# A graph-attention kernel on one core: ScalarE writes the raw edges of the second tile of a pair into PSUM, and four matmul groups change their place in TensorE's queue

## Chip, cores and metric

One Trainium2 chip, one core. The metric is the time of one execution on the device in microseconds, the median of three runs.

## What is computed

Two graph layers over N = 4096 nodes with F = 128 features and a dense 4096 x 4096 adjacency matrix of which some 0.4% of the entries are edges. Layer 0 is an attention layer with H = 8 heads, layer 1 a softmax over the edges of a node. Cut to what matters:

```python
h = (x @ W.T).reshape(n, 8, 16)
attn = a_src[:, None, :] + a_dst[None, :, :] + adj[:, :, None] * edge_W[:, 0] + edge_b
attn = where(adj > 0, attn, -inf)            # 4096 x 4096 x 8
attn = where(attn >= 0, attn, 0.2 * attn)
attn = softmax(attn, axis=1)
y = layernorm(einsum('ijh,jhd->ihd', attn, h).reshape(n, 128) @ fuse_W.T + fuse_b) * ln_g + ln_b
x = layernorm(x + relu(y))
# layer 1
logits = where(adj != 0, adj * (x @ H_v)[None, :], min)
x = layernorm(x + softmax(logits, axis=1) @ x)
```

## The kernel before

Layer 0 takes most of the time (from about 28 to 1370 us of the span). It goes over 4 blocks `ib` of 1024 target nodes, and in each over 32 tiles of 128 source nodes, two tiles at a time: a **pair** `kp`. The kernel has 64 pairs. A pair has 16 **slots** `s`; slot s does head h = s // 2 of tile q = s % 2. One slot is

- on TensorE `next_head` (L543): two bf16 matmuls that add to the PSUM tile `z_ps[:, q]` (two banks for each q) what turns the logits of the previous head into those of this one, so that over the 16 slots `z_ps[:, 0]` and `z_ps[:, 1]` go through the 8 heads;
- on VectorE L1017: one operation over 128 x 1024 elements which reads `z_ps[:, q]`, takes the maximum with a column and subtracts one of the two 1024-column halves of `vals[:, r + q]`, and writes `weights[:, q, h]`. `vals` holds, for each tile, "no edge" minus the edge in its first half and five times the absolute value of that in its second;
- on ScalarE L729: the exponential of `weights[:, q, h]` in place;
- on TensorE `gather` (L551): for a group g of four heads and a tile q, the products of the weights with `h_tile`. The work of a pair is 16 gathers, 8 for each g, numbered n = 0 to 7; one gather is four matmuls of 256 columns on four 32-column strips of the array, and the trace lists each fp32 matmul twice (8 rows for a gather). The second half (g = 1) of a pair's gathers is done in the slots of the next pair.

At the start of a pair the logits have to begin with the raw edges. `raw_edges` (L533) writes 4 times the adjacency tile into `z_ps[:, q]` with six bf16 matmuls: the tile is split by GpSimd into an upper part, a rest and a lower part of the rest (L447, L449), and each part is multiplied by 4 times the identity. It is done in slot 0 for q = 0 and in slot 1 for q = 1, ahead of `next_head`. In every slot TensorE waits until the VectorE operation two slots back is finished (that is the one that read the same half of `z_ps`).

The places of the gathers are written out by hand:

```python
LATE = {s: (s - 1,) for s in range(1, 9)}      # g = 1 of the pair before: gather s - 1 in slot s
EARLY = {9: (0,), 10: (1,), 11: (2,), 12: (3,), 13: (4, 5), 14: (6, 7)}   # g = 0 of this pair
```

The other preparations for the next pair are spread over the engines: VectorE's `no_edges` (L912, two operations in slot 0) writes "no edge" marks into the second half of `vals`; GpSimd's `prepare` subtracts the edge (L442, twice), splits the edges (L447, L449, twice) and scales `h_tile` (`hidden`, L454, L456, twice; each waits for a gather that last read that half of `h_tile`, through `agg_mm[1]`); ScalarE's `both_signs` (L704, after slots 10 and 12) makes the second half of `vals` as the absolute value of five times the first. `adj_in` is a ring of four tiles (`AHEAD`); SyncE reloads a tile (`adj_tiles`) when `neg_ready` and `adj_mm` say that its readers are done. ScalarE's `leave` copies the finished sums of a block out of PSUM in slots 2 and 9 of the next block's first pair.

Of the kernel before, what the change touches and what calls it, by code (L numbers as in the profile page):

```python
# [12 lines left out]
P = 128  # L13
N = 4096
F = 128
H = 8
# [48 lines left out]
LATE = {s: (s - 1,) for s in range(1, 9)}  # L65
# [3 lines left out]
def gnn_kernel(nc, xT, x, adjT, wT, w, attn, edge, edge_col, fuse, rows, pick, ident, out):  # L69
# [5 lines left out]
    with ExitStack() as ctx:  # L75
# [48 lines left out]
        rest = sb("rest", [P, 2, IB])  # L124
# [26 lines left out]
        q_range = sb("q_range", [P, 4])  # L151
        q_check = sb("q_check", [P, CH])
# [46 lines left out]
        d_rows_mm = sem("d_rows_mm")  # L199
        d_diag_ready = sem("d_diag_ready")  # L200
# [8 lines left out]
        parts_ready = sem("parts_ready")  # L209
        id_ready = sem("id_ready")  # L210
# [94 lines left out]
        def _(sp):  # L305
# [123 lines left out]
        def _(pool):  # L429

            pool.sem_inc(agg_n_ready, NG)
            nc.gpsimd.memset(h_tile[:, :, :, :], 0.0).then_inc(zeroed, 1)
            nc.gpsimd.memset(src_cols[:, :], 0.0).then_inc(zeroed, 1)
            nc.gpsimd.memset(hx_tile[:, :], 0.0).then_inc(zeroed, 1)
            pool.wait_ge(zeroed, 3)
# [54 lines left out]
            pool.wait_ge(v_ready, 1)  # L490
# [7 lines left out]
        def _(pe):  # L498
# [28 lines left out]
            def largest_d():  # L527

                pe.wait_ge(zeroed, 5)
                pe.wait_ge(d_diag_ready, 1)  # L530
                nc.tensor.matmul(ps[:, 0, 0:H], ones[:, :], top_diag[:, :], start=True, stop=True).then_inc(d_top_mm, 1)

            def raw_edges(kp, m, q, r):  # L533

                pe.wait_ge(adj_arrived[r], m * 16 + 16)
                pe.wait_ge(parts_ready, kp * 2 + q + 1)
                for n, part in enumerate((upper(adj_in[:, r, :]), upper(rest[:, q, :]), lower(rest[:, q, :]))):
                    for b in range(NH):
                        last = nc.tensor.matmul(z_ps[:, q, b, :], id_4[:, :], part[:, b * HALF:(b + 1) * HALF], start=n == 0, stop=n == 2,  # L539
                                                skip_group_check=True)  # L540
                last.then_inc(adj_mm, 1)
# [24 lines left out]
            def pair(ib, kp, m, r, start=False, second=False, stop=False, previous=True):  # L566

                for s in range(SLOTS):
                    h, q = s // 2, s % 2
                    pe.wait_ge(score_ready, kp * SLOTS + s + 1)  # L570
                    if h == 0:
                        raw_edges(kp, m, q, r + q)
                    next_head(ib, q, h)
                    if s == 1 and start and not previous:
                        pe.wait_ge(d_max_ready, 1)
                        nc.tensor.matmul(ps[0:H, 1, 0:P], d_max[:, :], ident_sb[:, :], start=True, stop=True).then_inc(d_rows_mm, 1)
                    if s == 3 and start and not previous:
                        largest_d()
                    if s == 1 and second:
                        pe.wait_ge(agg_ready[1], ib * NH)  # L580
# [50 lines left out]
            def largest_score(m):  # L631

                pe.wait_ge(score_max_ready, m + 1)
                nc.tensor.matmul(ps[0:1, 4, 0:P], score_top[:, 0:1], ident_sb[:, :], start=True, stop=True).then_inc(score_rows_mm, 1)
                pe.wait_ge(score_top_ready, m + 1)
                nc.tensor.matmul(ps[:, 5, 0:1], ones[0:1, :], score_top[0:1, 1:2], start=True, stop=True).then_inc(score_top_mm, 1)
# [56 lines left out]
        def _(act):  # L693
            act.wait_ge(zeroed, 4)
# [10 lines left out]

            for i in range(NT // HT):
# [9 lines left out]
            for r in range(2):  # L716
                both_signs(r, r)
# [7 lines left out]
            def pair(ib, kp, r, previous=False, first=False):  # L725
# [15 lines left out]
            def block_weights(ib, previous):  # L741
                kp = ib * PAIRS
                pair(ib, kp, 0, previous, not previous)
                pair(ib, kp + 1, 2)
                with act.Fori(1, PAIRS // 2) as jj:
                    pair(ib, kp + jj * 2, 0)
                    pair(ib, kp + jj * 2 + 1, 2)

            block_weights(0, False)
            with act.Fori(1, NB) as ib:  # L750
                block_weights(ib, True)
# [33 lines left out]
            act.wait_ge(parts_ready, STEPS + 2)  # L785
# [106 lines left out]
        def _(dve):  # L892
# [22 lines left out]
            dve.wait_ge(zeroed, 3)  # L915
# [482 lines left out]
```

## Time and profile before

| | |
|---|---|
| median of 3 runs | 1674.24 us (1673.19 to 1674.6) |
| the profiled execution's own time | 1673.11 us |
| its span, first to last instruction | 1671.3 us |
| busy: VectorE | 1548.8 us (93%) |
| busy: ScalarE | 1491.7 us (89%) |
| busy: TensorE matmuls | 1417.2 us (85%) |
| busy: GpSimd | 896.9 us (54%) |

The profile is one execution. Busy shares are means over the whole span, over stages with different limits; the order of single instructions at a place that repeats tells more. Times in the rows are microseconds from the start of the span. PE is the matmul part of TensorE and PEld its weight loads, DVE is VectorE, ACT ScalarE, POOL GpSimd. In a timeline a row begins with start and duration; rows of equal instructions are merged and the count stands behind an x; in brackets stands the idle time of the engine ahead of the row and what ended it. Consecutive instructions of an engine overlap a little, so that the distance of their starts is shorter than the duration of one.

### The profile page before, as it was taken

To read this page: it belongs to the slowest core of one execution; us is meant where nothing else is said; L and a number is where in the kernel's file an instruction comes from. 1 tells how busy PE (TensorE), PEld (TensorE's weight loads), DVE (VectorE), ACT (ScalarE), POOL (GpSimd) and SP (SyncE) were. 2 spreads that over 40 slices of the span, in tenths; PEclk is the share of its full clock that TensorE was granted. 3 is DMA by queue.
4 is the path that set the end of the run, shared out by engine and by line. 5 is a ranking of instruction groups with operands and counts; after the bars stand their busy time and mean duration, and the time that the engine had idled before them with its cause. 6 is when DMAs were issued, how large, how long until landed. Compare 5 with 4: busy or idle time off the path is not lost.

```text
span 1671.3 us, 37801 instructions
## 1 busy us (share of the span) xinstructions
PE 1417.2 (85%) x13278; PEld 603.4 (36%) x13278; DVE 1548.8 (93%) x1583; ACT 1491.7 (89%) x1552; POOL 896.9 (54%) x663
## 2 busy tenths in 40 slices
PE   5888888888888888888888888888888886899997
PEld 3222222222222222222222222222222235899997
DVE  6899999999999999999999999999999999777775
ACT  4899999999999999999999999999999996778874
POOL 1666666666666667666666676666666742000000
PEclk8899999999999999999999999999999998899999
DMA  5111111111111211111112111111121103888774
GB/s 175 41 53 49 52 51 50 54 54 52 53 49 51 77 50 51 51 52 52 50 51 76 50 50 51 52 52 50 51 75 50 51 27 108 299 272 318 273 273 144
DMA packets 50528, 148.04 MB, mean 89 GB/s; under 512 B 6784, under 2 KB 15488, under 8 KB 50464
## 3 DMA queue, kind: packets, MB, share of 16 engines
q1 hardware_dynamic: 50464, 147.17, 27.1%
q8 instruction: 42, 0.69, 0.2%
q14 instruction: 22, 0.18, 0.0%
HBM read 144.13 MB, written 2.62 MB: 88 GB/s over the span
## 4 chain that ended last, share of the span: by engine, by line
PE 37%; DVE 37%; issue 22%; DVEq 2%; ACT 0%; POOL 0%; DMA 0%; SPq 0%; POOLq 0%; ACTq 0%
DVE big L1017 34%; PE ps L675 14%; PE ps L539 11%; PE ps L546 5%; PE ps L560 5%; DVEq L1015 2%; PE ps L612 1%; PE ps L510 0%; DVE big L1205 0%; DVE fifth L1237 0%; DVEq L1017 0%; DMA big<-xT 0%; DVE big L1208 0%; DVE y_sum L1211 0%; POOL fifth L442 0%
## 5 line engine op out<-in xcount | busy, mean ns | idle before, releaser
L1017 DVE SCALAR_TENSOR_TENSOR big<-ps,low_d,fifth 128x1024 f32<-128x1024 f32 x1024 | 1232.4, 1276 | 33.0 <-PE ps L546 32.5
L729 ACT ACTIVATE big<-big,w_exp 128x1024 f32<-128x1024 f32 x1024 | 1151.9, 1144 | 80.2 <-DVE big L1017 52.7
L560 PE MATMUL ps<-big,h_tile 128*32 128x256 f32 x8192 | 629.7, 391 | 3.6 <-POOL h_tile L456 3.6
L546 PE MATMUL ps<-q_rows,pick_sb 24*128 24x512 bf16 x2048 | 399.6, 387 | 164.7 <-DVE big L1017 162.5
L442 POOL TENSOR_TENSOR fifth<-fifth,adj_in 128x1024 f32<-128x1024 f32 x128 | 325.7, 2565 | 387.7 <-DVE fifth L912 352.2
L546 PEld LDWEIGHTS ps<-q_rows,pick_sb 24*128 24x128 bf16 x2048 | 96.2, 91 | 639.5 <-DVE big L1017 554.5
L560 PEld LDWEIGHTS ps<-big,h_tile 128*32 128x32 f32 x8192 | 175.6, 108 | 230.3 <-issue 190.0
L449 POOL TENSOR_TENSOR rest<-rest 128x1024 bf16<-128x1024 f32 x128 | 242.9, 1898 | 10.0
L447 POOL TENSOR_TENSOR rest<-adj_in 128x1024 f32<-128x1024 f32 x128 | 242.3, 1893 | 0.0
L675 PE MATMUL ps<-fifth,big 128*128 (+1 forms) x2048 | 230.4, 276 | 5.5 <-DVE big L1298 5.5
L675 PEld LDWEIGHTS ps<-fifth,big 128*128 128x128 f32 x2048 | 230.2, 193 | 5.6 <-DVE big L1298 5.6
L1298 DVE SCALAR_TENSOR_TENSOR big<-agg,big 128x1024 f32<-128x1024 f32 x128 | 150.8, 1221 | 51.5 <-ACT big L867 51.5
L867 ACT ACTIVATE big<-agg,stat 128x1024 f32<-128x1024 f32 x128 | 154.7, 1237 | 44.2 <-PE ps L675 42.8
L704 ACT ACTIVATE fifth<-fifth 128x1024 f32<-128x1024 f32 x130 | 135.5, 1042 | 2.3 <-DVE fifth L954 2.3
L539 PE MATMUL ps<-rest,id 128*128 128x512 bf16 x512 | 137.1, 389 | 0.0
L539 PE MATMUL ps<-adj_in,id 128*128 128x512 bf16 x256 | 80.3, 394 | 44.5 <-DVE big L1017 39.5
L454 POOL TENSOR_TENSOR h_tile<-hid,f_all 128x128 f32 (+1 forms) x128 | 51.5, 402 | 80.0 <-PE ps L560 80.0
L912 DVE TENSOR_SCALAR fifth<-adj_in 128x1024 f32<-128x1024 f32 x130 | 83.4, 682 | 5.6 <-DMA adj_in<-adjT 5.2
L539 PEld LDWEIGHTS ps<-rest,id 128*128 128x128 bf16 x512 | 49.2, 96 | 67.2 <-issue 1.3
L539 PEld LDWEIGHTS ps<-adj_in,id 128*128 128x128 bf16 x256 | 14.6, 97 | 77.7 <-issue 66.6
L612 PE MATMUL ps<-fuse_c,agg 128*128 128x256 f32 x128 | 32.0, 413 | 7.8 <-DVE agg L1245 5.4
L493 POOL TENSOR_TENSOR big<-big,rows_sb 128x512 f32<-128x512 f32 x8 | 10.1, 1267 | 44.1 <-DVE big L1208 26.2
(141 smaller groups left out, 289.3 us busy)
## 6 DMA issues: line engine op xcount, KB each, us to landing
adj_in<-adjT SPq DMA_DIRECT2D x128, 512.0 KB, 4.0
agg<-adjT SPq DMA_DIRECT2D x128, 512.0 KB, 5.2
z_wide<-z_inv_rows SPq DMA_DIRECT2D x32, 128.0 KB, 4.6
big<-xT SPq DMA_DIRECT2D x4, 512.0 KB, 5.5
adj_in<-x SPq DMA_DIRECT2D x4, 512.0 KB, 4.3
out<-big SPq DMA_DIRECT2D x8, 256.0 KB, 6.1
big<-pick SPq DMA_DIRECT2D x1, 512.0 KB, 8.0
q_rows<-big SPq DMA_DIRECT2D x24, 16.0 KB
```

What stands on the lines that cost most here:

```text
L442: nc.gpsimd.tensor_tensor(vals[:, r, 0:IB], vals[:, r, IB:2 * IB], adj_in[:, r, :], ALU.subtract).then_inc(neg_ready, 1)
L447: nc.gpsimd.tensor_tensor(rest[:, q, :], adj_in[:, r, :], upper(adj_in[:, r, :]), ALU.subtract).then_inc(rest_ready, 1)
L449: nc.gpsimd.tensor_tensor(lower(rest[:, q, :]), rest[:, q, :], upper(rest[:, q, :]), ALU.subtract).then_inc(parts_ready, 1)
L539: last = nc.tensor.matmul(z_ps[:, q, b, :], id_4[:, :], part[:, b * HALF:(b + 1) * HALF], start=n == 0, stop=n == 2, skip_group_check=True)
L546: last = nc.tensor.matmul(z_ps[:, q, b, :], pick_sb[b * HP:b * HP + QT, h, :], q_rows[b * HP:b * HP + QT, ib * IB + b * HALF:ib * IB + (b ...
L560: last = nc.tensor.matmul(acc[c * HP:(c + 1) * HP, g, b, half * QUART:(half + 1) * QUART], h_tile[:, q, g * HG + c, :], weights[:, q, g * ...
L675: last = nc.tensor.matmul(sums1(s, t), e_all[:, q % ES, t * P:(t + 1) * P], fifth[:, bass.ds(jt * XW, F + 1)], start=start and t % 2 == 0, ...
L704: nc.scalar.activation(vals[:, r, IB:2 * IB], vals[:, r, 0:IB], ACT.Abs, scale=1.0 / ALPHA).then_inc(abs_ready, 1)
L729: nc.scalar.activation(weights[:, q, h, :], weights[:, q, h, :], ACT.Exp, scale=w_exp[:, h:h + 1]).then_inc(weight_ready, 1)
L867: nc.scalar.activation(e_all[:, q % ES, :], ring[:, q, :], ACT.Exp, scale=stat[:, 4, bass.ds(jt, 1)], bias=stat[:, 5, 0:1]).then_inc(e_raw, 1)
L1017: nc.vector.scalar_tensor_tensor(out=weights[:, q, h, :], in0=z_ps[:, q, :, :].rearrange("p b n -> p (b n)"), scalar=low_d[:, bass.ds((jt ...
L1298: nc.vector.scalar_tensor_tensor(out=e_all[:, q % ES, :], in0=ring[:, q, :], scalar=0.0, in1=e_all[:, q % ES, :], op0=ALU.not_equal, op1=A ...
```

## The change

The raw edges of the second tile (q = 1) no longer go through TensorE. ScalarE writes 4 times the fp32 tile into `z_ps[:, 1]` (`raw_b`, one activation of 128 x 1024), after it has seen slot 15 of the pair before finished and ahead of that slot's exponential. TensorE waits for `raw_copied` in slot 1. GpSimd therefore splits only one tile of a pair. ScalarE's `both_signs` is done for one tile of the pair, after slot 11; for the other GpSimd makes the second half of `vals` itself: `fives` = 5 times the edges, later added to the "no edge" marks; VectorE waits for `signs_b_ready` in slot 1. The gathers n = 0 to 3 of the old pair (g = 1), which had stood behind `next_head` in slots 1 to 4, now stand together in slot 1 ahead of its `next_head`; slots 2 to 4 have no gather. SyncE's reload of an odd tile waits for `raw_copied` in place of `adj_mm`. The order in GpSimd's `prepare` is new. Ahead of the first pair, VectorE no longer splits the second tile. Some semaphores are merged, and ScalarE's loops are written out for the last block so that the last pair has no `raw_b`.

```diff
-LATE = {s: (s - 1,) for s in range(1, 9)}
+LATE = {s: (s - 1,) for s in range(5, 9)}
...
-                    sp.wait_ge(adj_mm, kk * AHEAD + r + 1)
+                    sp.wait_ge((adj_mm, raw_copied)[r % 2], kk * AHEAD + r + 1)
...
             def prepare(kp, jj, r):
 
-                for q in range(2):
-                    no_edge_minus(kp * 2 + 2 + q, (r + 2 + q) % AHEAD)
-                adj_parts(kp * 2 + 2, (r + 2) % AHEAD, 0)
-                for q in range(2):
-                    hidden(kp * 2 + q, jj * 2 + q, q)
-                adj_parts(kp * 2 + 3, (r + 3) % AHEAD, 1)
+                nxt = (r + 2) % AHEAD
+                no_edge_minus(kp * 2 + 2, nxt)
+                pool.wait_ge(no_edge_ready, kp * 2 + 4)
+                pool.wait_ge(signs_b_ready, kp + 1)
+                nc.gpsimd.tensor_tensor(fives[:, :], adj_in[:, nxt + 1, :], five_col[:, 0:1].to_broadcast([P, IB]), ALU.mult).then_inc(fives_ready, 1)
+                no_edge_minus(kp * 2 + 3, nxt + 1)
+                hidden(kp * 2, jj * 2, 0)
+                pool.wait_ge(adj_mm, AHEAD + kp * 2 + 2)
+                nc.gpsimd.tensor_tensor(rest[:, :], adj_in[:, nxt, :], upper(adj_in[:, nxt, :]), ALU.subtract).then_inc(rest_ready, 1)
+                hidden(kp * 2 + 1, jj * 2 + 1, 1)
+                pool.wait_ge(rest_ready, kp + 2)
+                nc.gpsimd.tensor_tensor(lower(rest[:, :]), rest[:, :], upper(rest[:, :]), ALU.subtract).then_inc(parts_ready, 1)
+                pool.wait_ge(fives_ready, kp + 1)
+                nc.gpsimd.tensor_tensor(vals[:, nxt + 1, IB:2 * IB], vals[:, nxt + 1, IB:2 * IB], fives[:, :], ALU.add).then_inc(signs_b_ready, 1)
...
                     pe.wait_ge(score_ready, kp * SLOTS + s + 1)
-                    if h == 0:
-                        raw_edges(kp, m, q, r + q)
+                    if s == 0:
+                        raw_edges(kp, m, r)
+                    if s == 1:
+                        if second:
+                            pe.wait_ge(agg_ready[1], ib * NH)
+                        if previous or not start:
+                            for n in range(4):
+                                gather(kp - 1, 1, n, second, start)
+                        pe.wait_ge(raw_copied, AHEAD + kp * 2 + 2)
                     next_head(ib, q, h)
...
+            def raw_b(m, r):
+
+                act.wait_ge(adj_arrived[r], m * 16 + 16)
+                nc.scalar.activation(z_ps[:, 1, :, :].rearrange("p b n -> p (b n)"), adj_in[:, r, :], ACT.Identity, scale=4.0).then_inc(raw_copied, 2)
...
                     act.wait_ge(score_ready, SC0 + kp * SLOTS + s + 1)
+                    if s == SLOTS - 1 and not last:
+                        raw_b(m + (r + 2) // AHEAD, (r + 3) % AHEAD)
                     nc.scalar.activation(weights[:, q, h, :], weights[:, q, h, :], ACT.Exp, scale=w_exp[:, h:h + 1]).then_inc(weight_ready, 1)
...
-                    if s in (10, 12):
-                        q = (s - 10) // 2
-                        both_signs(kp * 2 + 2 + q, (r + 2 + q) % AHEAD)
+                    if s == 11:
+                        both_signs(kp * 2 + 2, (r + 2) % AHEAD)
...
-                    if h == 0:
-                        dve.wait_ge(abs_ready, k + 1)
+                    if first and h == 0:
+                        dve.wait_ge(abs_ready, q + 1)
+                    elif s == 0:
+                        dve.wait_ge(abs_ready, kp + 2)
+                    elif s == 1:
+                        dve.wait_ge(signs_b_ready, kp + 1)
```

## Rows read from the trace of the kernel before

**Rows 1.** The page: busy time by engine, and the costliest group of instructions.

```profile
PE 1417.2 (85%) x13278; PEld 603.4 (36%) x13278; DVE 1548.8 (93%) x1583; ACT 1491.7 (89%) x1552; POOL 896.9 (54%) x663
...
L1017 DVE SCALAR_TENSOR_TENSOR big<-ps,low_d,fifth 128x1024 f32<-128x1024 f32 x1024 | 1232.4, 1276 | 33.0 <-PE ps L546 32.5
```

**Rows 2.** Waits of VectorE, 58 to 1370 us: sum in us, times, longest.

```profile
DVE big L1017 <- PE ps L546: 27.0, 60, 0.8
```

**Rows 3.** Timeline of all engines, VectorE's rows from one pair to the next.

```profile
499.79 16.77 DVE L1017 SCALAR_TENSOR_TENSOR big<-ps,low_d,fifth 128x1024 f32<-128x1024 f32 x14
...
516.48 1.28 DVE L912 TENSOR_SCALAR fifth<-adj_in 128x1024 f32<-128x1024 f32 x2
...
517.68 1.28 DVE L1017 SCALAR_TENSOR_TENSOR big<-ps,low_d,fifth 128x1024 f32<-128x1024 f32 x1
...
519.40 17.97 DVE L1017 SCALAR_TENSOR_TENSOR big<-ps,low_d,fifth 128x1024 f32<-128x1024 f32 x15 [0.44 <-PE ps L546]
```

**Rows 4.** Timeline of TensorE's matmuls over the same change of pairs.

```profile
515.51 0.62 PE L539 MATMUL ps<-adj_in,id 128*128 128x512 bf16 x2 [0.62 <-DVE big L1017]
515.97 1.06 PE L539 MATMUL ps<-rest,id 128*128 128x512 bf16 x4
516.96 0.39 PE L546 MATMUL ps<-q_rows,pick_sb 24*128 24x512 bf16 x2
517.28 0.62 PE L539 MATMUL ps<-adj_in,id 128*128 128x512 bf16 x2
517.75 1.06 PE L539 MATMUL ps<-rest,id 128*128 128x512 bf16 x4
518.74 0.39 PE L546 MATMUL ps<-q_rows,pick_sb 24*128 24x512 bf16 x2
519.06 0.64 PE L560 MATMUL ps<-big,h_tile 128*32 128x256 f32 x8
```

**Rows 5.** Timeline of TensorE behind layer 0's slots: eight gathers in a row.

```profile
1379.28 3.66 PE L560 MATMUL ps<-big,h_tile 128*32 128x256 f32 x64
```

**Rows 6.** Timeline of ScalarE: slots 1 to 12 of one pair, and a copy from PSUM.

```profile
499.91 11.87 ACT L729 ACTIVATE big<-big,w_exp 128x1024 f32<-128x1024 f32 x10 [0.62 <-DVE big L1017]
511.69 1.04 ACT L704 ACTIVATE fifth<-fifth 128x1024 f32<-128x1024 f32 x1
512.64 2.18 ACT L729 ACTIVATE big<-big,w_exp 128x1024 f32<-128x1024 f32 x2
...
1372.65 1.04 ACT L723 COPY agg<-ps 128x512 f32<-128x512 f32 x2
```

**Rows 7.** Timeline of GpSimd: first and last of a pair's eight rows.

```profile
517.24 5.10 POOL L442 TENSOR_TENSOR fifth<-fifth,adj_in 128x1024 f32<-128x1024 f32 x2 [5.72 <-DVE fifth L912]
...
530.43 1.90 POOL L449 TENSOR_TENSOR rest<-rest 128x1024 bf16<-128x1024 f32 x1
```

**Rows 8.** Timeline of the first pair: VectorE and GpSimd.

```profile
31.19 0.28 DVE L983 TENSOR_REDUCE d_top<-ps 8x1 f32<-8x128 f32 x1 [0.96 <-PE ps L576]
...
37.27 4.68 POOL L442 TENSOR_TENSOR fifth<-fifth,adj_in 128x1024 f32<-128x1024 f32 x2 [35.52 <-ACT f_all L732]
...
46.08 0.20 POOL L456 COPY h_tile<-f_all 128x8 f32 x1
...
48.20 1.28 DVE L1017 SCALAR_TENSOR_TENSOR big<-ps,low_d,fifth 128x1024 f32<-128x1024 f32 x1 [3.63 <-PE ps L546]
...
49.75 1.28 DVE L1017 SCALAR_TENSOR_TENSOR big<-ps,low_d,fifth 128x1024 f32<-128x1024 f32 x1 [0.27 <-PE ps L546]
...
57.33 1.28 DVE L1017 SCALAR_TENSOR_TENSOR big<-ps,low_d,fifth 128x1024 f32<-128x1024 f32 x1 [0.80 <-PE ps L546]
```

**Rows 9.** Stretches of the first pair: length, each engine's busy us (count), granted clock.

```profile
32.00:34.00 2.00, 0.00 (x0) 0.00 (x0) 1.93 (x4) 0.00 (x0) 0.00 (x0) 1.00 0.13 25
34.00:36.00 2.00, 0.90 (x6) 0.52 (x6) 1.97 (x4) 1.68 (x2) 0.00 (x0) 1.00 0.50 115
36.00:38.00 2.00, 0.52 (x2) 0.10 (x2) 2.00 (x3) 1.47 (x3) 0.73 (x1) 0.53 0.97 330
```

More of the change, by code:

```diff
@@ L209, in gnn_kernel @@
         parts_ready = sem("parts_ready")
+        raw_copied = sem("raw_copied")
+        fives_ready = sem("fives_ready")
+        signs_b_ready = sem("signs_b_ready")
         id_ready = sem("id_ready")
@@ L527, in largest_d, with raw_edges @@
             def largest_d():
-                pe.wait_ge(zeroed, 5)
-                pe.wait_ge(d_diag_ready, 1)
+                pe.wait_ge(zeroed, 6)
+                pe.wait_ge(d_max_ready, 2)
                 nc.tensor.matmul(ps[:, 0, 0:H], ones[:, :], top_diag[:, :], start=True, stop=True).then_inc(d_top_mm, 1)
-            def raw_edges(kp, m, q, r):
+            def raw_edges(kp, m, r):
                 pe.wait_ge(adj_arrived[r], m * 16 + 16)
-                pe.wait_ge(parts_ready, kp * 2 + q + 1)
-                for n, part in enumerate((upper(adj_in[:, r, :]), upper(rest[:, q, :]), lower(rest[:, q, :]))):
+                pe.wait_ge(parts_ready, kp + 1)
+                for n, part in enumerate((upper(adj_in[:, r, :]), upper(rest[:, :]), lower(rest[:, :]))):
                     for b in range(NH):
-                        last = nc.tensor.matmul(z_ps[:, q, b, :], id_4[:, :], part[:, b * HALF:(b + 1) * HALF], start=n == 0, stop=n == 2,
+                        last = nc.tensor.matmul(z_ps[:, 0, b, :], id_4[:, :], part[:, b * HALF:(b + 1) * HALF], start=n == 0, stop=n == 2,
                                                 skip_group_check=True)
-                last.then_inc(adj_mm, 1)
+                last.then_inc(adj_mm, 2)
             def next_head(ib, q, h):
@@ L575, in pair @@
                         pe.wait_ge(d_max_ready, 1)
-                        nc.tensor.matmul(ps[0:H, 1, 0:P], d_max[:, :], ident_sb[:, :], start=True, stop=True).then_inc(d_rows_mm, 1)
+                        nc.tensor.matmul(ps[0:H, 1, 0:P], d_max[:, :], ident_sb[:, :], start=True, stop=True).then_inc(d_top_mm, 1)
                     if s == 3 and start and not previous:
                         largest_d()
-                    if s == 1 and second:
-                        pe.wait_ge(agg_ready[1], ib * NH)
                     if previous or not start:
@@ L715, in _ @@
                     nc.scalar.copy(pick_sb[:, :, :], pick_in[0:QB]).then_inc(id_ready, 1)
-            for r in range(2):
-                both_signs(r, r)
+            both_signs(0, 0)
+            raw_b(0, 1)
+            both_signs(1, 1)
             def leave(ib, g):
@@ L723, in leave, with pair @@
                     nc.scalar.copy(agg[:, g, bass.ds(ib * IB + b * HALF, HALF)], acc[:, g, b, :]).then_inc(agg_ready[g], 1)
-            def pair(ib, kp, r, previous=False, first=False):
+            def pair(ib, kp, m, r, previous=False, first=False, last=False):
                 for s in range(SLOTS):
@@ L736, in pair, with two_pairs @@
                         leave(ib - 1, 1)
-                    if s in (10, 12):
-                        q = (s - 10) // 2
-                        both_signs(kp * 2 + 2 + q, (r + 2 + q) % AHEAD)
[L741 to L744, printed above, removed]
-                with act.Fori(1, PAIRS // 2) as jj:
[L746 to L751, printed above, removed]
+                    if s == 11:
+                        both_signs(kp * 2 + 2, (r + 2) % AHEAD)
+            def two_pairs(ib, jj, previous=False, first=False, last=False):
+                kp, m = ib * PAIRS + jj * 2, ib * (PAIRS // 2) + jj
+                pair(ib, kp, m, 0, previous, first)
+                pair(ib, kp + 1, m, 2, last=last)
+            two_pairs(0, 0, first=True)
+            with act.Fori(1, PAIRS // 2) as jj:
+                two_pairs(0, jj)
+            with act.Fori(1, NB - 1) as ib:
+                two_pairs(ib, 0, previous=True)
+                with act.Fori(1, PAIRS // 2) as jj:
+                    two_pairs(ib, jj)
+            two_pairs(NB - 1, 0, previous=True)
+            with act.Fori(1, PAIRS // 2 - 1) as jj:
+                two_pairs(NB - 1, jj)
+            two_pairs(NB - 1, PAIRS // 2 - 1, last=True)
             leave(NB - 1, 0)
@@ L783, in middle @@
                         leave(NB - 1, 1)
[L785 removed]
+            act.wait_ge(signs_b_ready, STEPS // 2 + 1)
             act.wait_ge(score_ready, SC0 + NB * PAIRS * SLOTS)
```

59 lines of the change are left out of this document (26 added, 33 removed).

## Prediction, made before the changed kernel was run

> **What bounds the kernel now.** I read the page first. VectorE is busy 93% of the span, and 1232 of its 1549 us are the 1024 operations of L1017 [rows 1]. The idle time ahead of them, 33.0 us, ends almost always with a `next_head` of TensorE. So in layer 0 VectorE sets the pace, and whatever it waits for is a `next_head`.
>
> Second view: VectorE's waits over the steady part. There are 60 waits for `next_head`, 27.0 us together [rows 2]: about one for each pair, 0.45 us. Third view: the timeline from one pair to the next, where the wait stands. Fourteen L1017 in 16.77 us with 1.28 us for the last give a distance of (16.77 - 1.28) / 13 = 1.19 us from start to start; so the operation of slot 15 starts at 499.79 + 13 x 1.19 = 515.27. Then come the two `no_edges` at 516.48, slot 0 at 517.68, and slot 1, which could follow at 517.68 + 1.19 = 518.87 but starts at 519.40, idle for 0.44 us [rows 3].
>
> Fourth view: TensorE over the same microseconds. When slot 14 is done it writes the raw edges of tile 0 (515.51), `next_head` of slot 0 (516.96), the raw edges of tile 1 (517.28), `next_head` of slot 1 (518.74), then the first gather (519.06) [rows 4]. From the start of `next_head` of slot 1 to VectorE's slot 1 are 519.40 - 518.74 = 0.66 us. The queue runs without a hole from 515.51, so the stall of a pair is TensorE work in a row: raw, head, raw, head. From slot 1 to slot 15 are 14 x 1.19 = 16.7 us and from slot 15 to the next slot 1 519.40 - 515.27 = 4.1 us: a period of 20.8 us. So what moves `next_head` of slot 1 moves the period.
>
> **The change, part by part.**
>
> *The raw edges of tile 1 leave TensorE.* They take 518.74 - 517.28 = 1.46 us in this queue [rows 4]. Were nothing put in their place, `next_head` of slot 1 could start at 517.28, VectorE would not wait, and 0.44 to 0.5 us a pair would be won: some 27 us in all [rows 2].
>
> *Four gathers are put in exactly that place.* A gather alone is 0.64 us, eight in a row are 3.66 us, so one more costs (3.66 - 0.64) / 7 = 0.43 us [rows 4, 5]. Four are 0.64 + 3 x 0.43 = 1.93 us, and as the next matmul starts 0.07 us before the end of what stands ahead of it (517.75 + 1.06 = 518.81 against 518.74), they take 1.86 us of the queue. `next_head` of slot 1 starts at 517.28 + 1.86 = 519.14, 0.40 us later than now, and VectorE's slot 1 at 519.80. The stall becomes 0.44 + 0.40 = 0.84 us a pair. The rows show matmuls only in the order of the program, none passing another. The Trainium skill, page "TensorE: Matmul & The Clock Gate", in the step-by-step of Part 2, says the same as a rule and against this change: matmuls stay in program order, and only weight loads are pulled ahead. By it the gathers delay the `next_head` behind them and the time goes up; if a ready `next_head` could pass them, the time would be that of the first rival.
>
> *Is there a wait for the gathers to lie in?* That hangs on ScalarE. Its ten exponentials from 499.91 are slots 1 to 10 and keep VectorE's distance; behind an L704 it runs at (2.18 - 1.14) = 1.04 us a slot, and L704 takes 0.95 us of the queue (512.64 - 511.69) [rows 6]. After the change: slot 10 starts at 510.64, slot 11 at 511.83, `both_signs` at 512.88, slots 12, 13, 14 at 513.82, 514.86, 515.90; slot 14 is done at 517.05. Slot 15 of VectorE is done at 516.55, so `raw_b` starts at about 516.94. Its price is not in the trace; the nearest rows are an activation of the same size from and to SBUF (0.95 us of the queue) and two 512-column copies out of PSUM (1.04 us together) [rows 6]. Far end below: 0.9, far end above: 1.3. I take 1.04, so the raw edges are in PSUM at 518.0. TensorE is free at 517.28. The wait into which the gathers are put is thus 0.7 to 1.0 us, room for two gathers but not for four: with four, `raw_copied` is old when TensorE comes to it, by 1.1 us. The price of `raw_b` comes onto the path only above 2.1 us.
>
> *The first gather needs the exponential of slot 14*, done at 517.05, 0.2 us ahead. That margin holds in 60 pairs. In the three first pairs of a block two more `leave` copies (about 0.95 us of queue [rows 6]) come at slot 9, of which ScalarE wins back 0.15 a slot: about 0.5 us late, 3 x 0.5 = 1.5 us. If all of ScalarE were 0.3 us later, each pair would pay 0.1 us, 6 us in all.
>
> *ScalarE's sum* does not change: one `both_signs` less, one `raw_b` more, near 18.5 of 20.8 us. *GpSimd* loses a split (two times 1.90) and gets two full operations: bounds 1.9 and 2.55 each [rows 7], so between 0 and 1.3 us more. It starts at 517.24 and ends now at 532.33; the second `hidden` keeps waiting for the last gather of slot 8, and behind it come 1.90 and 2.55: end about 533 to 535. The next raw edges start at 536.3, and `signs_b_ready` is wanted at 540. Covered; a further 4 us would show. *Reloads* of odd tiles wait for `raw_copied`, earlier than `adj_mm` was. *VectorE*: no operation is added to a pair.
>
> *Start.* VectorE loses the second split, but slot 0 of the first pair waits for transfers that don't change and starts as before. `next_head` of slot 1 comes without six matmuls at the low clock, so that the wait of 0.96 us at L983 goes (1.0 us) [rows 8]. GpSimd then reaches the first `hidden` with one operation (1.9 to 2.3 us) in place of two (3.8): 1.5 to 1.9 us earlier. TensorE's first gather waits for that `hidden`, and VectorE's 3.63 us hang on it [rows 8]. Together -2.7 us (bounds -1 and -3.5). *End*: ScalarE has 0.95 us less in its last pair, but the matmuls of the next stage arrive where it waits; taken as 0, bound -0.8.
>
> **Sum.** 63 pairs have gathers of an older pair: 63 x 0.40 = +25.2; blocks +1.5; start -2.7: +24.0. Against the profiled execution 1673.1 + 24.0 = 1697.1; the median lies 1.1 above it: **1698 us**, +1.4%. Own range, with the bounds above and a gather price of 0.39 to 0.45: 1686 to 1708. What a measurement can tell from no change is about 0.2%, 3 us.
>
> **The rivals.**
>
> *A. The change does what it says* (ends faster). The gathers cost the path nothing, since `next_head` of slot 1 would be held by `raw_copied` for as long. This decides from a gather price of 1.0 / 4 = 0.25 us, or a `raw_copied` 1.1 us later without loss elsewhere. Then the 27 us of stalls shrink to near zero: 1674.2 - 24 - 2.7 = 1647. Against it: 0.43 us a gather is read at two places. In between, four gathers at 1.46 us would give no change but the start: 1671. Chances 0.11, and 0.07 for the middle.
>
> *B. TensorE's clock falls* (slower, much). In slots 2 to 4 TensorE is left with `next_head` alone: between the end of slot 2's (519.95) and the start of slot 5's (about 523.6) it would be busy 2 x 0.39 = 0.78 us of 3.6. In the first pair now, after 2.00 us with none and 2.00 us with 0.90 us of matmuls, the granted clock fell from 1.00 (2.4 GHz) to half (1.2 GHz) [rows 9]. At half, slots with one gather go at 49.75 - 48.20 = 1.55 us, and from slot 10 to slot 15 it took 57.33 - 48.20 = 9.13 us in place of 5.95 [rows 8]. A fall in slot 5 would cost 5 x 0.36 + 3.2 = 5 us. The stretch is shorter than the one in the rows and has no pause as long as theirs, so I can't say in how many pairs it would happen: in 6 (+30 us, 1728) or in 30 (+150 us, 1848). With 12 to 18, 1758 to 1788. The skill's same page, "A second HAM failure mode", says that frequent small pauses between groups of matmuls can make the clock oscillate. Its rule would have the clock fall here again and again, which is this rival. For my forecast speaks that the pauses in the stretch are only 0.8 to 1.3 us. Chance 0.32.
>
> *C. ScalarE is late*: slots 12 to 15 come later than I have them or `raw_b` costs over 2.1 us, and both the gathers and `next_head` wait. At 0.3 us more a pair +19: 1717. Margins of 0.2 and 1.1 us speak against it. Chance 0.08.
>
> **How the numbers follow.** Forecast 0.42, A 0.11, middle 0.07, B 0.32, C 0.08. The middle (1671) lies on the bound of 0.2%, I count it as same. Faster 0.12, same 0.06, slower 0.82. The range leaves out A and the part of B with more than 20 falls (about 0.08): 1671 to 1798; the likeliest case's own range is 1686 to 1708.
>
> **What the changed profile would show.** Right: four gathers (32 matmuls in a row, about 1.93 us) between the two `next_head` of slots 0 and 1; the stall before slot 1 at 0.8 us and VectorE's steady waits near 27 + 25 = 52 us; `raw_b` of about 1.0 us ended before the gathers end; GpSimd idle before its first L442 of a pair for 3 us or more; the end of the first `hidden` at about 43.6 in place of 46.3. Rival A: stalls near 0. B: granted clock below 1.00 inside layer 0, and L546 with 0.6 us for two. C: the gathers' first weight load waits for ScalarE. The forecast is wrong if the gathers are cheaper in this place than 0.43 us, or if the clock does not hold at slots 2 to 4.

## The result, and the profile after

The changed kernel takes 1956.5 us (median of 4 runs, 1955.5 to 1958.4) against 1673.7 us for the kernel before on the same chip: 1.169 times as long, 95% interval 1.167 to 1.170, +283 us. My forecast was 1698 us, my range ended at 1798. The side was right, the size was not: the loss is more than ten times what the likeliest case had.

The page of the changed kernel: the busy line, the row of granted clock in 40 slices of the span (tenths of 2.4 GHz), and the two costliest groups with the new ScalarE write. They answer to [rows 1].

```profile
PE 1713.9 (88%) x12894; PEld 637.3 (33%) x12894; DVE 1601.4 (82%) x1581; ACT 1517.2 (78%) x1552; POOL 920.5 (47%) x664
...
PEclk7676666666666666766666666667666666899999
...
L1042 DVE SCALAR_TENSOR_TENSOR big<-ps,low_d,fifth 128x1024 f32<-128x1024 f32 x1024 | 1287.4, 1281 | 263.5 <-PE ps L550 261.2
...
L564 PE MATMUL ps<-big,h_tile 128*32 128x256 f32 x8192 | 895.9, 556 | 1.6 <-POOL h_tile L452 1.6
...
L718 ACT ACTIVATE ps<-adj_in 128x1024 f32<-128x1024 f32 x64 | 65.9, 1029 | 54.4 <-DVE big L1042 54.4
```

TensorE has 384 matmuls fewer and is busy 297 us longer. Its clock is at 6 or 7 tenths in every slice of layer 0, where the row of the kernel before has 9 (90% or more) behind the first two slices, and 8 in them for its first pair. VectorE's idle time ahead of its slot operation went from 33.0 us to 263.5 us, and what ends it is still `next_head`. That is 230 of the 283 us; the other 53 are in VectorE's busy time (1601.4 against 1548.8 us): operations that follow one another start 1.19 us apart and take 1.28 us [rows 3], and those that wait lose this overlap. (The lines have moved: L1042 is L1017 of before, L550 is L546, L564 is L560.)

Where in a pair the clock goes is seen in stretches of the changed kernel (length, busy us of each engine with count, granted clock, DMA share, GB/s):

```profile
488.00:490.00 2.00, 2.00 (x36) 0.94 (x28) 1.87 (x3) 1.84 (x3) 1.85 (x1) 1.00 0.68 186
490.00:492.00 2.00, 0.70 (x5) 0.11 (x4) 1.76 (x2) 1.49 (x2) 2.00 (x2) 1.00 0.83 277
492.00:494.00 2.00, 0.64 (x4) 0.14 (x4) 2.00 (x3) 1.91 (x3) 2.00 (x2) 0.54 0.15 61
494.00:496.00 2.00, 2.00 (x12) 0.37 (x12) 2.00 (x2) 1.96 (x2) 2.00 (x4) 0.50 0.00 0
```

and in the order of TensorE's matmuls in a pair like it (timeline: start, duration, count, idle time ahead):

```profile
81.61 1.93 PE L564 MATMUL ps<-big,h_tile 128*32 128x256 f32 x32
83.48 0.70 PE L550 MATMUL ps<-q_rows,pick_sb 24*128 24x512 bf16 x4
85.46 0.39 PE L550 MATMUL ps<-q_rows,pick_sb 24*128 24x512 bf16 x2 [1.28 <-DVE big L1042]
86.65 0.61 PE L550 MATMUL ps<-q_rows,pick_sb 24*128 24x512 bf16 x2 [0.81 <-DVE big L1042]
87.84 0.61 PE L550 MATMUL ps<-q_rows,pick_sb 24*128 24x512 bf16 x2 [0.58 <-DVE big L1042]
88.38 1.08 PE L564 MATMUL ps<-big,h_tile 128*32 128x256 f32 x8
89.39 0.61 PE L550 MATMUL ps<-q_rows,pick_sb 24*128 24x512 bf16 x2
```

The four gathers stand at 81.61 for the 1.93 us that I had for them. Then come the `next_head` of slots 1 to 4 alone. From 86.65 on two of them take 0.61 us in place of 0.39 and a gather 1.08 in place of 0.64: the clock is at half (1.2 GHz). It stays there although TensorE is now busy without a pause, to the slots with two gathers. VectorE follows TensorE at 1.55 us a slot in place of 1.19, as it did in the first pair of before [rows 8]:

```profile
446.16 1.28 DVE L1042 SCALAR_TENSOR_TENSOR big<-ps,low_d,fifth 128x1024 f32<-128x1024 f32 x1 [0.26 <-PE ps L550]
447.71 1.28 DVE L1042 SCALAR_TENSOR_TENSOR big<-ps,low_d,fifth 128x1024 f32<-128x1024 f32 x1 [0.27 <-PE ps L550]
449.26 1.28 DVE L1042 SCALAR_TENSOR_TENSOR big<-ps,low_d,fifth 128x1024 f32<-128x1024 f32 x1 [0.27 <-PE ps L550]
```

I counted the falls in layer 0 (from 58 us to the end of its slots) from the granted clock of stretches of 2 us; the time at half is the sum of 2 us x 2 x (1 - clock). Both are those of the one profiled execution of a kernel, the times below are medians. The changed kernel has **63 falls, one in each pair after the first, 1086 us at half in all, 17 us each**. The kernel before has none after its first pair.

### The profile page after: what moved, and what is told of

It is laid out like the page before. It is cut to its first block, busy times and chain, and to the rows that moved or that the text cites. A ratio compares the mean times of both kernels' runs of the same rounds, so it can differ in the third digit from the quotient of the medians.

```text
span 1955.3 us, 37146 instructions
## 1 busy us (share of the span) xinstructions
PE 1713.9 (88%) x12894; PEld 637.3 (33%) x12894; DVE 1601.4 (82%) x1581; ACT 1517.2 (78%) x1552; POOL 920.5 (47%) x664
## 4 chain that ended last, share of the span: by engine, by line
PE 82%; DVE 10%; issue 6%; DVEq 1%; DMA 0%; ACT 0%; SPq 0%; POOL 0%; ACTq 0%; POOLq 0%
PE ps L564 42%; PE ps L550 21%; PE ps L684 12%; DVE big L1042 8%; PE ps L543 5%; PE ps L621 1%; DMA rows_sb<-rows 0%; DVE big L1230 0%; DVEq L1042 0%; DVEq L1040 0%; DVE fifth L1262 0%; DVE big L1233 0%; DVE y_sum L1236 0%; POOL fifth L445 0%; DVE stat L1248 0%
## 5 line engine op out<-in xcount | busy, mean ns | idle before, releaser
L1042 DVE SCALAR_TENSOR_TENSOR big<-ps,low_d,fifth 128x1024 f32<-128x1024 f32 x1024 | 1287.4, 1281 | 263.5 <-PE ps L550 261.2
L564 PE MATMUL ps<-big,h_tile 128*32 128x256 f32 x8192 | 895.9, 556 | 1.6 <-POOL h_tile L452 1.6
L550 PE MATMUL ps<-q_rows,pick_sb 24*128 24x512 bf16 x2048 | 531.9, 524 | 187.7 <-DVE big L1042 187.3
L550 PEld LDWEIGHTS ps<-q_rows,pick_sb 24*128 24x128 bf16 x2048 | 100.0, 96 | 820.1 <-DVE big L1042 455.7
L564 PEld LDWEIGHTS ps<-big,h_tile 128*32 128x32 f32 x8192 | 235.0, 135 | 372.9 <-issue 318.4
L472 POOL TENSOR_TENSOR fifth<-fifth,fives 128x1024 f32<-128x1024 f32 x64 | 151.7, 2370 | 0.0
L470 POOL TENSOR_TENSOR rest<-rest 128x1024 bf16<-128x1024 f32 x64 | 121.5, 1898 | 0.0
L467 POOL TENSOR_TENSOR rest<-adj_in 128x1024 f32<-128x1024 f32 x64 | 121.0, 1890 | 0.0
L463 POOL TENSOR_TENSOR fives<-adj_in,five_col 128x1024 f32<-128x1024 f32 x64 | 120.9, 1888 | 0.0
L718 ACT ACTIVATE ps<-adj_in 128x1024 f32<-128x1024 f32 x64 | 65.9, 1029 | 54.4 <-DVE big L1042 54.4
L543 PE MATMUL ps<-rest,id 128*128 128x512 bf16 x256 | 74.2, 413 | 0.0
L713 ACT ACTIVATE fifth<-fifth 128x1024 f32<-128x1024 f32 x66 | 68.7, 1041 | 0.0
```

What stands on the lines that cost most here:

```text
L467: nc.gpsimd.tensor_tensor(rest[:, :], adj_in[:, nxt, :], upper(adj_in[:, nxt, :]), ALU.subtract).then_inc(rest_ready, 1)
L470: nc.gpsimd.tensor_tensor(lower(rest[:, :]), rest[:, :], upper(rest[:, :]), ALU.subtract).then_inc(parts_ready, 1)
L472: nc.gpsimd.tensor_tensor(vals[:, nxt + 1, IB:2 * IB], vals[:, nxt + 1, IB:2 * IB], fives[:, :], ALU.add).then_inc(signs_b_ready, 1)
L543: last = nc.tensor.matmul(z_ps[:, 0, b, :], id_4[:, :], part[:, b * HALF:(b + 1) * HALF], start=n == 0, stop=n == 2, skip_group_check=True)
L550: last = nc.tensor.matmul(z_ps[:, q, b, :], pick_sb[b * HP:b * HP + QT, h, :], q_rows[b * HP:b * HP + QT, ib * IB + b * HALF:ib * IB + (b ...
L564: last = nc.tensor.matmul(acc[c * HP:(c + 1) * HP, g, b, half * QUART:(half + 1) * QUART], h_tile[:, q, g * HG + c, :], weights[:, q, g * ...
```

## The experiments

Twelve runs, in which the gathers or stand-ins for them are moved, say whether it was the clock, what made it fall, what brings it back, and what the queue alone costs. Several use a **zero group**: four matmuls of 256 columns of the form of a gather, with zero weights, which adds zeros to a sum in PSUM. Gathers, zero groups and `raw_edges` use all 128 rows of the array and are called full-height here; `next_head` uses 24.

| run | late gathers ahead of slot 1's `next_head` | slots 1 to 8 with no gather or zero group behind `next_head` | falls | us at half | time, us | ratio to before |
|---|---|---|---|---|---|---|
| before | 0 | none | 0 | 0 | 1673 | 1 |
| changed | 4 | 1 to 4 | 63 | 1086 | 1956.5 | 1.169 (1.167 to 1.170) |
| fill_234 | 4 | 1 | 19 | 317 | 1778.5 | 1.064 (1.061 to 1.067) |
| fill_124 | 4 | 3 | 31 | 511 | 1827.7 | 1.092 (1.088 to 1.096) |
| fill_1234 | 4 | none | 0 | 0 | 1694.3 | 1.013 (1.012 to 1.015) |
| fill_24rows | 4 | 1 to 4 (24-row matmuls there) | 63 | 1086 | 1967.6 | 1.176 (1.174 to 1.178) |
| fill_5678 | 4 | 1 to 4 (two groups in 5 to 8) | 63 | 430 | 1864.7 | 1.114 (1.112 to 1.116) |
| gap_only | 0, kernel before | 2 to 4 | 63 | 338 | 1813.7 | 1.084 (1.083 to 1.086) |
| none_ahead | 0 | none | 6 | 120 | 1665.3 | 0.995 (0.993 to 0.997) |
| one_ahead | 1 | 1 | 42 | 780 | 1831.7 | 1.095 (1.089 to 1.101) |
| three_filled | 3 | none | 0 | 0 | 1669.1 | 0.997 (0.996 to 0.999) |
| two_filled | 2 | none | 0 | 0 | 1642.0 | 0.982 (0.980 to 0.983) |
| fill_wait | 0, a group in the wait | none | 1 | 17 | 1643.4 | 0.982 (0.980 to 0.983) |
| two_first | 2 | none | 0 | 0 | 1647.4 | 0.985 (0.983 to 0.986) |

### Is it the clock? Slots 2 to 4 filled, then 1 to 4

```diff
+            def nothing():
+                for c in range(HG):
+                    nc.tensor.matmul(acc[c * HP:(c + 1) * HP, 1, 0, 0:QUART], zero_w[:, :], hid[:, 0:QUART],
+                                     start=False, stop=False, skip_group_check=True)
...
                     if previous or not start:
+                        if s in (2, 3, 4):        # fill_1234: (1, 2, 3, 4)
+                            nothing()
                         for n in LATE.get(s, ()):
```

Expected of fill_234:

> The changed kernel with one gather-sized group of four matmuls (zero weights, added to a sum that they leave as it is) behind next_head in slots 2, 3 and 4: more work for TensorE, nothing else changed. Theory 1 (the clock falls because slots 2 to 4 have next_head alone): granted clock 1.00 through layer 0, and the time is my forecast for a clock that holds, 1698 us (1690 to 1708), with a stall of 0.84 us before slot 1 of each pair. Theory 2 (the empty slots are incidental; the pile of four gathers in slot 1 or ScalarE's write into PSUM slows TensorE): no better than 1956, rather 1960 to 1980, clock near 0.65.

Expected of fill_1234:

> The changed kernel with a gather-sized group with zero weights behind next_head in slots 1 to 4 (the run before had it in 2 to 4 and kept a fall every five pairs or so). Each slot now has as many full-height matmuls as the kernel before. If the clock is all that separates my forecast from the result: granted clock 1.00 in layer 0, 1698 us (1690 to 1708), VectorE idle 0.84 us before slot 1. If something else of the change costs time too, more than that at clock 1.00.

Filling 2 to 4 took 178 of the 283 us away and left 19 falls; filling slot 1 as well took the other falls away. So theory 2 falls: with more work on TensorE, and with the pile of four and ScalarE's write in place, the time is 1694.3 us. Theory 1 was right about the cause, but its first number was wrong: I had overlooked that slot 1 had lost its group as well. Waits of VectorE in layer 0 of fill_1234 (sum, times, longest):

```profile
DVE big L1052 <- PE ps L552: 52.2, 62, 1.4
```

That is 52.2 / 62 = 0.84 us a pair, the stall that I had worked out for a clock that holds. The changed kernel less this one, 1956.5 - 1694.3 = 262 us, is the price of 63 falls: 4.2 us each. The other 21 us are what the change costs with the clock held, nearly all of it the queue's.

### Is it the gap alone, or the change around it?

```diff
-LATE = {s: (s - 1,) for s in range(1, 9)}
+LATE = {1: (0,), 5: (1, 2), 6: (3, 4), 7: (5, 6), 8: (7,)}      # in the kernel before
```

> The kernel before with one line changed: the late gathers stand in slots 1, 5 (two), 6 (two), 7 (two) and 8, none in 2 to 4. No ScalarE write into PSUM, no pile of four. Theory 1: the clock falls in most pairs, below 0.85 through layer 0, and the time rises by over 100 us, to 1780 to 1950 (less than the changed kernel, if the double gathers in slots 5 to 7 bring the clock back sooner). Theory 2: clock 1.00 and 1674 to 1690 us, since slots with two gathers take TensorE 1.32 us against 1.19.

The kernel before with this one line changed, no ScalarE write and no pile, has a fall in each pair too, and is 141 us slower. TensorE around the empty slots of a pair of this run:

```profile
502.06 0.39 PE L546 MATMUL ps<-q_rows,pick_sb 24*128 24x512 bf16 x2 [0.72 <-DVE big L1017]
503.25 0.39 PE L546 MATMUL ps<-q_rows,pick_sb 24*128 24x512 bf16 x2 [0.80 <-DVE big L1017]
504.44 0.39 PE L546 MATMUL ps<-q_rows,pick_sb 24*128 24x512 bf16 x2 [0.81 <-DVE big L1017]
504.76 1.07 PE L560 MATMUL ps<-big,h_tile 128*32 128x256 f32 x16
505.76 0.43 PE L546 MATMUL ps<-q_rows,pick_sb 24*128 24x512 bf16 x2
506.12 1.94 PE L560 MATMUL ps<-big,h_tile 128*32 128x256 f32 x16
507.99 0.61 PE L546 MATMUL ps<-q_rows,pick_sb 24*128 24x512 bf16 x2
508.53 1.47 PE L560 MATMUL ps<-big,h_tile 128*32 128x256 f32 x16
509.93 0.39 PE L546 MATMUL ps<-q_rows,pick_sb 24*128 24x512 bf16 x2
```

Two things are to be seen. The fall is there (just before 506.0), behind three slots with a 24-row `next_head` each. And it is over by 509.9, behind three double gathers: 338 us at half over 63 falls, 5.4 us each in place of 17.

### What brings the clock back?

```diff
+                        if s in (5, 6, 7, 8):
+                            nothing()
```

> The changed kernel with the zero group behind the gather of slots 5 to 8, and nothing in slots 2 to 4: it adds full-height work only where the clock has already fallen. Theory a (the half level stays until slots 13 and 14 because next_head and one gather in turn do not bring the clock back, and two gathers in a slot do): a fall in nearly every one of the 63 pairs as before, but over after some 5 to 7 us in place of the 17 us of the changed kernel (1086 us at half over 63 falls); stretches at half 350 to 500 us in all, time 1850 to 1930. Theory b (the half level has a fixed length): about 17 us a fall again, and with the added work above 1956.

More work put on TensorE where the clock has already fallen, none where it falls: as many falls (63), 6.8 us each on the mean in place of 17, and 92 us less in time. So theory a: at half, `next_head` and one gather in turn do not bring the clock back in these runs, two groups in a slot do, in 5 to 7 us on the mean. Stretches of the changed kernel and of this one around a pair's middle, first the changed kernel, in which TensorE is busy all the time:

```profile
480.00:484.00 4.00, 4.00 (x30) 1.00 (x28) 2.60 (x3) 3.94 (x4) 0.00 (x0) 0.50 0.02 4
484.00:488.00 4.00, 4.00 (x35) 1.45 (x36) 3.10 (x4) 1.81 (x3) 0.00 (x0) 0.83 0.00 0
```

then fill_5678:

```profile
90.00:92.00 2.00, 2.00 (x19) 0.50 (x14) 1.24 (x2) 0.93 (x1) 0.00 (x0) 0.50 0.06 12
92.00:94.00 2.00, 2.00 (x22) 0.52 (x14) 1.08 (x1) 1.10 (x2) 0.00 (x0) 0.50 0.00 0
94.00:96.00 2.00, 2.00 (x24) 0.82 (x26) 1.28 (x1) 0.74 (x2) 0.22 (x1) 0.75 0.00 0
```

### Is busy time what counts?

```diff
-                for c in range(HG):                 # four
-                    nc.tensor.matmul(acc[c * HP:(c + 1) * HP, 1, 0, 0:QUART], zero_w[:, :], hid[:, 0:QUART],
+                for b in range(NH):                 # two
+                    nc.tensor.matmul(acc[:, 1, b, :], zero_w[:, :], q_rows[0:QT, b * HALF:(b + 1) * HALF],   # bf16, 24 rows
```

> As fill_1234, but the group is made of two bf16 matmuls of 24 rows and 512 columns, the form of next_head: the same time on TensorE (0.39 to 0.43 us), the same count of slots. Theory a (busy time is what keeps the clock): clock 1.00 and the time of fill_1234. Theory b (matmuls on 24 of the 128 rows count for little, and the fall came because the full-height gathers left): the clock falls as in the changed kernel, below 0.80, 1850 to 1960 us.

No. The same places filled with two bf16 matmuls of 24 rows each: 63 falls and 1086 us at half, as in the changed kernel, and 11 us more in time. Nothing but the form of the stand-in differs from fill_1234, and 273 us lie between them.

The two stand-ins are not quite of one length: a slot with the 24-row one keeps TensorE busy for 0.82 us, a slot with the zero group for 0.96. That does not explain the falls. Here are 4 us of fill_24rows at whose end a fall begins (just before 1053.8),

```profile
1050.00:1052.00 2.00, 2.00 (x30) 0.80 (x23) 2.00 (x4) 1.45 (x3) 1.85 (x1) 1.00 0.43 92
1052.00:1054.00 2.00, 1.56 (x9) 0.32 (x8) 2.00 (x2) 1.89 (x2) 2.00 (x2) 0.94 0.97 371
```

and 4 us of fill_1234, whose clock stays at 1.00 to the end of layer 0:

```profile
732.00:734.00 2.00, 1.46 (x8) 0.52 (x8) 2.00 (x3) 2.00 (x3) 0.00 (x0) 1.00 0.00 0
734.00:736.00 2.00, 1.43 (x20) 0.65 (x22) 2.00 (x4) 2.00 (x4) 1.31 (x1) 1.00 0.21 43
```

TensorE is busy for 3.56 us in the first and 2.89 us in the second, and the busier one falls. In the first all its matmuls from 1051.3 on are of 24 rows; in the second it does six of 128 rows for the raw edges, then the first of the gathers. Nor is it the pauses: the longest of TensorE in layer 0 is 0.52 us in fill_24rows and 0.78 us in fill_1234.

The stand-ins also differ in type, fp32 against bf16, but the type is not what keeps the clock. In the kernel before, from 515.51 to 519.06 us, TensorE has no fp32 matmul, only twelve bf16 ones of 128 rows and four of 24 [rows 4]; it does the same at every change of pairs, and its clock holds at all of them. In fill_24rows the clock falls 2.5 us behind the last full-height matmul. The matmuls of `raw_edges` and of `next_head` are both bf16, on 512 columns and with 128 columns of weights; 128 rows against 24 is what sets them apart. So what kept the clock up in this kernel were the full-height matmuls; `next_head` did next to nothing for it.

### How small a hole?

```diff
+                        if s in (1, 2, 4):
+                            nothing()
```

> As fill_1234 (no fall, 1694 us) but with slot 3 left with next_head alone: one hole in place of three. If a single slot without a full-height group is enough: falls in some pairs, between fill_1234 and fill_234 (which had slot 1 empty, 20 falls, 1779 us): 5 to 25 falls, 1710 to 1800 us. If one hole is harmless: no fall, 1694.

A hole in one slot of 16 gives 31 falls and 133 us over fill_1234, more than I had expected and more than a hole in slot 1 (19 falls). Just ahead of a fall of this run:

```profile
83.22 0.64 PE L575 MATMUL ps<-hid,zero_w 128*32 128x256 f32 x8
84.00 0.39 PE L552 MATMUL ps<-q_rows,pick_sb 24*128 24x512 bf16 x2
85.19 0.39 PE L552 MATMUL ps<-q_rows,pick_sb 24*128 24x512 bf16 x2 [0.80 <-DVE big L1052]
85.50 0.64 PE L575 MATMUL ps<-hid,zero_w 128*32 128x256 f32 x8
86.38 0.39 PE L552 MATMUL ps<-q_rows,pick_sb 24*128 24x512 bf16 x2 [0.23 <-DVE big L1052]
86.70 0.64 PE L566 MATMUL ps<-big,h_tile 128*32 128x256 f32 x8
87.57 0.60 PE L552 MATMUL ps<-q_rows,pick_sb 24*128 24x512 bf16 x2 [0.23 <-DVE big L1052]
```

One pause of 0.80 us is the longest in it. Where each slot from 1 to 8 has its group, as in fill_1234, one missing group was enough.

### ScalarE's part without the move: none, one, and the wait filled

```diff
# none_ahead: as the changed kernel, but
-                            for n in range(4):
-                                gather(kp - 1, 1, n, second, start)
-LATE = {s: (s - 1,) for s in range(5, 9)}
+LATE = {s: (s - 1,) for s in range(1, 9)}
# one_ahead: range(1), LATE from slot 2; fill_wait: none_ahead with nothing() ahead of the wait for raw_copied
```

Expected of none_ahead:

> The changed kernel with the gathers 0 to 3 put back behind next_head of slots 1 to 4, so that only ScalarE's and GpSimd's part of the change is left. Theory 1 (empty slots): clock 1.00; the raw edges of tile 1 are gone from TensorE's queue, raw_copied comes at about the end of next_head of slot 0 plus 0.7 us, the stall of 0.45 us a pair goes: 1674 - 27 - 2.7 = 1645 us (1642 to 1652). Theory 2 (ScalarE's write into PSUM is what slows TensorE): clock below 0.8, over 1850. If raw_copied is late by more than I have it, 1650 to 1674 at clock 1.00.

Expected of one_ahead:

> As the last, but one gather (n = 0) ahead of next_head of slot 1, the others in slots 2 to 4. It needs 0.57 us of the 0.7 to 1.0 us in which TensorE waits for raw_copied. Both theories as for the last, 1645 us with theory 1: the wait has room for one gather, so no difference to none ahead beyond 2 us.

Expected of fill_wait:

> None ahead (the gathers at their old places) with the zero group in slot 1 ahead of the wait for raw_copied, where TensorE waited 0.6 to 0.8 us. If the falls that none_ahead kept (about 61 us at half in 720) came from that hole: clock 1.00, no stall, 1638 to 1644 us, 2% under the kernel before. If the hole is not it, 1660 to 1668 as none_ahead.

With ScalarE's and GpSimd's part alone the stall is gone: VectorE's rows of none_ahead, from one pair to the next and without an idle time in brackets,

```profile
416.73 19.16 DVE L1039 SCALAR_TENSOR_TENSOR big<-ps,low_d,fifth 128x1024 f32<-128x1024 f32 x16
435.81 1.28 DVE L932 TENSOR_SCALAR fifth<-adj_in 128x1024 f32<-128x1024 f32 x2
437.01 19.16 DVE L1039 SCALAR_TENSOR_TENSOR big<-ps,low_d,fifth 128x1024 f32<-128x1024 f32 x16
```

a period of 437.01 - 416.73 = 20.3 us in place of 20.8. TensorE waits 62 times for `raw_copied`, 43.6 us in all, 0.70 us each (worked out: 0.7 to 1.0):

```profile
328.72 0.39 PE L550 MATMUL ps<-q_rows,pick_sb 24*128 24x512 bf16 x2
329.93 0.39 PE L550 MATMUL ps<-q_rows,pick_sb 24*128 24x512 bf16 x2 [0.82 <-ACT ps L715]
330.25 0.64 PE L564 MATMUL ps<-big,h_tile 128*32 128x256 f32 x8
330.85 0.39 PE L550 MATMUL ps<-q_rows,pick_sb 24*128 24x512 bf16 x2
331.16 0.64 PE L564 MATMUL ps<-big,h_tile 128*32 128x256 f32 x8
332.04 0.59 PE L550 MATMUL ps<-q_rows,pick_sb 24*128 24x512 bf16 x2 [0.24 <-DVE big L1039]
```

But here too that wait is the hole behind which the clock falls, 6 times in the run, 120 us at half, and the time is 1665 and not 1645. The expectation's 1.00 for the clock was wrong. With the zero group in the wait 1 fall is left and the time is 1643.4 us, as expected. one_ahead is the surprise: one gather moved ahead leaves slot 1 without a group behind its `next_head`, and 42 falls come of it, 1832 us. My expectation had no difference at all between it and none_ahead. It had reckoned the queue and nothing else, which was the mistake of the prediction once more: what a gather leaves behind at its old place was not in it.

### What the queue costs with the clock held: two, three and four ahead

> The changed kernel with only two gathers ahead of next_head of slot 1, the others in slots 3 to 8, and the zero group behind next_head of slots 1 and 2, so that each slot has a gather or its stand-in. Queue: next_head of slot 1 starts 1.00 us after the first gather, VectorE's slot 1 at most 0.1 us late. 1674 - 31 (the period without a stall is 20.3 us, measured in none_ahead) - 3 + 63 x 0.07 = 1645 us (1638 to 1652), against 1698 for four ahead: 0.43 us a gather. If the price of a gather in this place is not the queue's, no difference to fill_1234.

> As two_filled (1642 us) and fill_1234 (four ahead, 1694 us) with three gathers ahead of next_head of slot 1, the fourth in slot 4, and the zero group in slots 1 to 3. By the queue: next_head of slot 1 starts 0.64 + 2 x 0.43 - 0.07 = 1.43 us after the first gather, 0.03 us before where the kernel before has it, so the stall is 0.41 us, as before the change: 1642 + 63 x 0.41 = 1668 us (1664 to 1672), clock 1.00 in layer 0. If the price of four came from something that only four do (the exponential of slot 14 late, GpSimd), near 1645.

Two, three and four gathers ahead, each with its empty slots filled, take 1642.0, 1669.1 and 1694.3 us. The steps are 27.1 and 25.2 us, over 63 pairs 0.43 and 0.40 us a gather. VectorE's waits over layer 0, first of two_filled, then of three_filled:

```profile
DVE big L1052 <- PE ps L552: 1.6, 3, 0.5
```

```profile
DVE big L1052 <- PE ps L552: 25.2, 59, 0.9
```

Three gathers stall VectorE by as much as the raw edges did that they replace (27.0 us over 60 waits [rows 2]); two fit into the wait; the fourth costs 0.40 us more. two_filled is the fastest version, 1.8% under the kernel before, fill_wait the same within their intervals.

### The first pair

```diff
# two_filled, and in the first pair
+                    if start and not previous:
+                        for _ in range({1: 1, 2: 4, 3: 1, 4: 1, 5: 1, 6: 1, 7: 1, 8: 1}.get(s, 0)):
+                            nothing()
```

> two_filled (1642 us) with the zero group also in slots 1 to 8 of the very first pair, where TensorE has next_head alone and the clock falls to half until about 54 us. If the first pair's fall is the same thing: granted clock 1.00 from 30 to 60 us, slots 10 to 15 of the first pair at 1.2 us in place of 1.55 to 2.4, 3 us less: 1639 us. If the clock still falls before slot 9 or a group stands in the way of next_head: no difference or up to 2 us more.

It fell all the same, only later, at about 39 us in place of 33, with one group a slot from slot 3 on, and a pause of TensorE of 1.03 us among them (at 35.6). So a group in each slot is no guarantee. The first pair ended where it did without the groups (57.43 against 57.26). Layer 0 ends at 1340.8 against 1340.4 us. Most of the 5 us by which the run is slower is lost behind it, in layer 1, where TensorE waits once for 3.5 us that two_filled does not have; why the two differ there stays open.

## Why the prediction was wrong

**The working of the likeliest case came out, but for the clock.** With the clock held by the zero groups, the change costs 1694.3 - 1672.6 = 21.7 us, where the sum had 24.0; the stall was 0.84 us as forecast; the third gather cost 0.43 us and the fourth 0.40. `raw_b` is 1.03 us on the mean (bounds 0.9 to 1.3). GpSimd's new operations are 1.89 and 2.37 us (bounds 1.9 to 2.55) and in fill_1234 it is idle for 5.2 us on the mean before a pair's first operation. TensorE's gathers wait for an exponential three times there, in the first pairs of three blocks as forecast (1.5 us):

```profile
PE ps L566 <- ACT big L757: 1.7, 3, 0.6
```

At the start VectorE's slot 10 of the changed kernel came at 44.80 us in place of 48.20 [rows 8], 3.4 us earlier, where I had 2.7.

**The step that failed is the choice between it and rival B.** Rival B is what happened, with 0.32 against 0.42. The prediction put it like this: "The stretch is shorter than the one in the rows and has no pause as long as theirs", and "For my forecast speaks that the pauses in the stretch are only 0.8 to 1.3 us". Neither the length nor the pause was what decided: fill_124 falls with one empty slot, gap_only falls in each pair with no pause of TensorE over 0.83 us, fill_24rows with none over 0.52. fill_24rows shows what decided. I had measured the danger in busy time of TensorE, 0.78 of 3.6 us against 0.90 of 4, which are nearly the same share, and took `next_head` for as good as a gather. In [rows 9] the 0.90 us before the fall were two `next_head` and one matmul of 8 rows and 8 columns, nothing at full height. Slots 2 to 4 of the changed kernel are the same thing, and slot 1, which the prediction did not count among the empty ones, adds another `next_head` with nothing behind it.

**The number of falls was the term that was mis-sized.** I had 6 to 30 of 63, and my range held 20. It was 63. The price of one was 5 us in the text (slots 5 to 9 at 1.55 us, then the 3.2 us of the first pair); measured it is 262 / 63 = 4.2 us. With the right count my own price gives 63 x 5 = 315 us, 2013 us with the queue's part, 3% over what was measured.

**What the page's rule was worth.** The rival that I set beside it came about: 63 falls with pauses of at most 1.4 us. The Trainium skill says in "TensorE: Matmul & The Clock Gate", under "A second HAM failure mode", that small pauses between groups of matmuls let the clock go down and up again. The trace agrees that the clock goes up and down with pauses this small, with 17 us at half after each fall. But the pauses alone do not say whether it falls: with none over 0.52 us it fell 63 times (fill_24rows), with 0.78 us it held (fill_1234). I had quoted the page and weighed it less than a comparison of two busy shares.

Rival A was wrong as I had reckoned it: there is a wait for the gathers to lie in, but for two of them, and only if others take their old places. Rival C did not occur.

## What to carry to other kernels

When matmuls are moved within a queue, look at what the engine is left with at the place they leave, not only at where they go. A group that costs nothing in its slot, because TensorE waits there anyway, may be what keeps the engine at full clock. If the place it leaves looks like one in the trace where the clock fell, price a fall in each repetition.

## What the runs showed of the hardware that was not expected

- Matmuls on 24 of 128 rows in bf16 did not hold TensorE's clock. At the same places full-height fp32 groups gave 0 falls and 1694 us, 24-row ones 63 falls and 1968 us; one of these came in 4 us in which TensorE was busy for 3.56. Bf16 matmuls on all 128 rows, with four of 24 among them, did hold it, for 3.5 us at each change of pairs in the kernel before.
- Busy time alone did not bring it back either. The changed kernel has TensorE busy for 4.00 of 4.00 us at 0.50, and stays there for 17 us on the mean; with two groups in a slot it is 5 to 7 us. "TensorE: Matmul & The Clock Gate" of the Trainium skill, under "Why this matters for your kernels", gives as the way to full rate that TensorE be kept busy; in these runs the measurement differs for `next_head` and one gather in turn, and it decides.
- One slot in sixteen without a full-height group cost 31 falls and 133 us; ahead of the fall shown the longest pause is 0.80 us.
- ScalarE writes 1024 columns into PSUM in 1.03 us, as fast as its activation of the same size from SBUF to SBUF (1.04 us). Matmuls that add to what it wrote take their usual 0.39 us.
